# A graph-and-mixer layer on one core: mixer over 37 groups of edges, one-hots in eight pieces, gate matrix and joining on VectorE, dense experts in blocks of 128 rows

**Profiler page.** The page is one execution under the profiler, slowest core; times in us unless marked ns, Lnnn a source line. Parts: engine busy times, 40 slices in busy tenths (PEclk is TensorE's granted clock), DMA queues, the critical chain, the costliest instruction groups (busy, mean ns, idle before and its releaser), DMA issues. The chain is left out here.

```text
span 1579.4 us, 26074 instructions
## 1 busy us (share of the span) xinstructions
PE 1266.5 (80%) x7477; PEld 1064.2 (67%) x7477; DVE 606.2 (38%) x1655; ACT 312.8 (20%) x845; POOL 766.8 (49%) x727
## 2 busy tenths in 40 slices
PE   4936866858898989888159999999966736999977
PEld 3634656656777868588039989899845625888864
DVE  5642343552414232324843332333435871121115
ACT  2510200003111120202022322232313121212211
POOL 1157566677767677610315555555521013555543
PEclk9967977679998999995559999999968557999995
DMA  5084222433323233302037889877670204666659
GB/s 125 6 281 122 61 79 78 138 94 104 91 87 98 84 87 94 88 23 82 1 120 242 259 271 322 255 254 242 198 162 10 69 12 156 211 206 215 213 152 237
DMA packets 141656, 222.23 MB, mean 141 GB/s; under 512 B 18440, under 2 KB 90530, under 8 KB 141591
## 3 DMA queue, kind: packets, MB, share of 16 engines
q1 hardware_dynamic: 107627, 136.82, 28.3%
q0 software_dynamic: 32880, 84.30, 18.2%
q10 hardware_dynamic: 1084, 0.28, 0.1%
HBM read 189.32 MB, written 37.55 MB: 144 GB/s over the span
## 5 line engine op out<-in xcount | busy, mean ns | idle before, releaser
L626 POOL DMA_INDIRECT graph_rows<-scaled_nodes,src_idx x391 | 412.3, 1054 | 185.5 <-issue 110.9
L994 PE MATMUL graph_psum<-graph_hot,graph_rows 128*128 128x128 f32 x1568 | 218.6, 307 | 27.2 <-DVE graph_hot L720 18.6
L994 PEld LDWEIGHTS graph_psum<-graph_hot,graph_rows 128*128 128x128 f32 x1568 | 213.1, 221 | 34.8 <-DVE graph_hot L720 21.3
L1536 PE MATMUL graph_experts_psum<-graph_experts_xT,graph_experts_w1s 128*128 128x128 f32 x1360 | 167.9, 277 | 4.7 <-DMA graph_experts_w1s<-in_gnn_w 4.4
L1536 PEld LDWEIGHTS graph_experts_psum<-graph_experts_xT,graph_experts_w1s 128*128 128x128 f32 x1360 | 159.9, 193 | 6.9 <-DVE graph_experts_xT L1454 4.7
L1546 PE MATMUL graph_experts_psum<-graph_experts_w2s,graph_experts_hidden 128*128 128x256 f32 x672 | 159.0, 380 | 0.7 <-ACT graph_experts_hidden L1504 0.7
L1428 POOL DMA_INDIRECT graph_pairs<-graph_experts_y,graph_experts_y_idx x84 | 87.1, 1037 | 125.7 <-DVE graph_experts_x_idx L1458 90.0
L1504 ACT ACTIVATE graph_experts_hidden<-graph_experts_psum,graph_experts_b1T 128x128 f32<-128x128 f32 x340 | 96.9, 368 | 223.0 <-PE graph_experts_psum L1536 222.6
L732 DVE TENSOR_SCALAR graph_base_bc<-graph_base_bc 128x1 f32<-128x1 f32 x49 | 7.5, 154 | 330.5 <-PE graph_psum L994 310.1
L1546 PEld LDWEIGHTS graph_experts_psum<-graph_experts_w2s,graph_experts_hidden 128*128 128x128 f32 x672 | 121.3, 191 | 13.8 <-issue 0.9
L1420 POOL DMA_INDIRECT graph_experts_x<-graph_tokens,graph_experts_x_idx x90 | 90.1, 1001 | 57.5 <-DVE graph_experts_x_idx L1458 31.3
(11 more groups left out here) (459 smaller groups left out, 1597.5 us busy)
## 6 DMA issues: line engine op xcount, KB each, us to landing
graph_experts_w1s<-in_gnn_w SPq DMA_DIRECT2D x64, 512.0 KB, 4.9
graph_experts_w2s<-in_gnn_w SPq DMA_DIRECT2D x64, 512.0 KB, 4.8
dense_experts_w1s<-in_ffn_W SPq DMA_DIRECT2D x29, 512.0 KB
dense_experts_w2s<-in_ffn_W SPq DMA_DIRECT2D x29, 512.0 KB, 3.9
graph_rows<-scaled_nodes,src_idx POOLq DMA_INDIRECT x391, 2.8
graph_pairs<-graph_blank SPq DMA_DIRECT2D x1, 5600.0 KB
graph_combine_y<-graph_pairs SPq DMA_DIRECT2D x5, 1120.0 KB
dense_combine_y<-dense_pairs SPq DMA_DIRECT2D x5, 1120.0 KB
```

The costliest lines, as they stand in the source:

```text
L626: nc.gpsimd.indirect_dma_start(out=rows[:, GC * n + c, :], out_offset=None, in_=a.h_dram[:, :], in_offset=bass.IndirectOffsetOnAxis(ap=a.s ...
L994: done = nc.tensor.matmul(seg[:, c * W:(c + 1) * W], rows[:, GC * (g % RING) + e, c * 128:(c + 1) * 128], hot[:, e, :], start=e == 0, stop ...
L1536: done = nc.tensor.matmul(up_ps[v][:, j * W * B:(j + 1) * W * B], w1s[:, n, c, j * 128:(j + 1) * 128], xT[:, v, c, :], start=c == 0, stop= ...
```

**Starting point.**

| what | value |
|---|---|
| median of 3 runs | 1581.91 us (1579.99 to 1585.97) |
| profiled execution, its own time | 1581.21 us |
| its span in the profile | 1579.4 us |
| mean granted clock of TensorE | 0.854 |
| PE busy | 1266.5 us (80%) |
| DVE busy | 606.2 us (38%) |
| ACT busy | 312.8 us (20%) |
| POOL busy | 766.8 us (49%) |

**Task.**

```python
xn = layernorm(x)
# graph layer with 64 experts
h = xn * rsqrt(clip(deg_out, 1))[:, None]
m = segment_sum(h[src], dst, 3125) * rsqrt(clip(deg_in, 1))[:, None]
g = m @ W_gc + b_gc + xn @ W_res + b_res
core = moe(g)            # top 2 of 64 experts: gelu(t @ w1 + b1) @ w2 + b2, gates by softmax of the two logits
y = g + core
gnn = batch_norm(y)      # over the nodes
# mixer: low-rank attention (8 heads), then a feed-forward of 1024 with residuals
a = layernorm(xn) @ Wx + bx
fx = attention(a) @ Wo + bo + xn
mix = gelu(layernorm(fx) @ W1 + b1) @ W2 + b2 + fx
x = x + gnn + mix
# dense experts: the top 2 of 8 by softmax, hidden 512
x = x + sum_e gate_e * (gelu(layernorm(x) @ W1_e + b1_e) @ W2_e + b2_e)
```

**Change tried.** The one-hot of a group is built by eight instructions, one for each 128 edges, instead of one. The mixer's five parts stand beside groups 11 to 18, 19 to 25, 26 to 33, 34 to 40 and 41 to 47; the count batches stand beside groups 4 to 8, three each from group 5 on, and the degree and own-node work beside groups 9 and 10. The gate matrix is built on VectorE at the start of the combine from the one-hots of the routing, which are kept for it; the join with the nodes is on VectorE. The column sums of the graph's combine open and close with their own matmuls. The dense experts run in blocks of 128 rows with four sets of weights.

```diff
+MIX_AT = (11, 19, 26, 34, 41, 48)
-CUTS = {..., E_FFN: Cut(E_FFN, wide=2, unroll=2)}
+CUTS = {..., E_FFN: Cut(E_FFN, wide=1, unroll=4)}

                 def mark_nodes(base, nodes):
-                    nc.vector.scalar_tensor_tensor(
-                        hot[:], r.row[0:TE, 0:W].unsqueeze(1).broadcast_to([TE, GC, W]), base,
-                        nodes.broadcast_to([TE, GC, W]), ALU.add, ALU.is_equal).then_inc(s["unit_ready"], 1)
+                    for c in range(GC):
+                        done = nc.vector.tensor_scalar(hot[:, c, :], r.row[0:TE, 0:W], base, nodes(c), ALU.add, ALU.is_equal)
+                    done.then_inc(s["unit_ready"], 1)

# VectorE's order (TensorE's follows it)
-                for n in range(7):
-                    mark(2 * n)
-                    mark(2 * n + 1)
-                    segment(4 + n)
+                mark(0)
+                mark(1)
+                segment(4)
+                for n in range(4):
+                    for x in range(3):
+                        mark(2 + 3 * n + x)
+                    segment(5 + n)
                 keep_degree()
-                segment(11)
                 scale_own_nodes(range(0, 4))
-                segment(12)
+                segment(9)
                 scale_own_nodes(range(4, 7))
...
+                added_up_to(9)
+                add_own_nodes(range(0, 7))
                 dve.wait_ge(s["blanked"], 32)
                 stage_q(0)
-                segment(15)
+                segment(10)
                 keep_q(0)
-                segment(16)
                 add_biases()
                 for g in range(NG):
-                    first = 17 + 6 * g
+                    first, last = MIX_AT[g], MIX_AT[g + 1]
...
# TensorE's mixer
                 for g in range(NG):
-                    first = 17 + 6 * g
+                    first, last = MIX_AT[g], MIX_AT[g + 1]
+                    longer = last - first - 7
                     segment(first)
                     attention(g)
                     segment(first + 1)
...
                     turn_h2(g)
                     pe.wait_ge(s["h2T_kept"], U * g + U)
-                    up(g, range(0, 3))
+                    up(g, range(0, 2 - longer))
                     segment(first + 2)
-                    up(g, range(3, 6))
+                    up(g, range(2 - longer, 4 - longer))
                     segment(first + 3)
-                    up(g, range(6, 8))
+                    up(g, range(4 - longer, 6))
+                    if longer:
+                        segment(first + 4)
+                        up(g, range(6, 7))
+                    segment(last - 3)
+                    up(g, range(6 + longer, 8))
                     down(g, (0,))
-                    segment(first + 4)
+                    segment(last - 2)
                     down(g, (1, 2))
...
# route: GpSimd
-                nc.gpsimd.tensor_tensor(part[:], hot[0][:], pick(q.gates, 0), ALU.mult).then_inc(s["gates_spread"], 1)
-                nc.gpsimd.tensor_tensor(rank[:], hot[1][:], pick(q.gates, 1), ALU.mult).then_inc(s["gates_spread"], 1)
-                pool.wait_ge(s["gates_spread"], 2)
-                nc.gpsimd.tensor_tensor(q.logits[:], part[:], rank[:], ALU.add).then_inc(s["gates_spread"], 1)

# combine
-            @block.gpsimd
-            def _(pool):
+            @block.vector
+            def _(dve):
+                nc.vector.tensor_tensor(q.logits[:], q.hot[0][:], gate_of(0), ALU.mult).then_inc(s["spread"], 1)
+                nc.vector.tensor_tensor(of_one[:], q.hot[1][:], gate_of(1), ALU.mult).then_inc(s["spread"], 1)
+                dve.wait_ge(s["spread"], 2)
+                nc.vector.tensor_tensor(q.logits[:], q.logits[:], of_one[:], ALU.add).then_inc(s["spread"], 1)
                 for g in range(NG):
...
-                    pool.wait_ge(s["second"], U * (g + 1))
-                    nc.gpsimd.tensor_tensor(home[:, at, :], home[:, at, :], total[:, at, :], ALU.add).then_inc(s["joined"], 1)
...
+                    dve.wait_ge(s["second"], U * (g + 1))
+                    nc.vector.tensor_tensor(home[:, at, :], home[:, at, :], total[:, g % 2], ALU.add).then_inc(s["joined"], 1)
```

More of the change, by code:

```diff
@@ L64, in __init__ @@
         self.blocks = self.loads * wide
-CUTS = {E_GNN: Cut(E_GNN, wide=1, unroll=4), E_FFN: Cut(E_FFN, wide=2, unroll=2)}
+CUTS = {E_GNN: Cut(E_GNN, wide=1, unroll=4), E_FFN: Cut(E_FFN, wide=1, unroll=4)}
 @contextmanager
@@ L737, in segment @@
                             group = dve.snap(((j + 65 - count) >> 6).with_bounds(min_val=0, max_val=1) + g)
-                            mark_nodes(base_bc[:, ds(group, 1)], dst_t[:, :, ds(group, 1)])
+                            mark_nodes(base_bc[:, ds(group, 1)], lambda c: dst_t[:, c, ds(group, 1)])
                         else:
-                            mark_nodes(base_bc[:, g:g + 1], dst_t[:, :, g:g + 1])
+                            mark_nodes(base_bc[:, g:g + 1], lambda c: dst_t[:, c, g:g + 1])
                     dve.sem_inc(s["rows_free"], 1)
@@ L862, in _ @@
                 group_tables()
-                mark_nodes(base_bc[:, 0:1], dst_t[:, :, 0:1])
+                mark_nodes(base_bc[:, 0:1], lambda c: dst_t[:, c, 0:1])
                 key_maximum()
@@ L900, in _ @@
                         stage_q(g + 1)
-                    segment(first + 2)
-                    segment(first + 3)
-                    segment(first + 4)
+                    for n in range(first + 2, last - 1):
+                        segment(n)
                     if g + 1 < NG:
                         keep_q(g + 1)
-                    segment(first + 5)
+                    segment(last - 1)
                     add_mix(g)
-                segment(EG - 2)
                 segment(EG - 1)
@@ L1093, in _ @@
                 attention_state()
-                own_nodes(range(0, 2))
+                own_nodes(range(0, 1))
                 segment(2)
-                own_nodes(range(2, 4))
+                own_nodes(range(1, 3))
                 segment(3)
[L1098 to L1104, removed]
+                own_nodes(range(3, 5))
+                count_halves(0)
+                count_halves(1)
+                segment(4)
+                own_nodes(range(5, 7))
+                for n in range(4):
+                    for x in range(3):
+                        count_halves(2 + 3 * n + x)
+                    segment(5 + n)
                 spread_degrees()
-                segment(11)
                 broadcast_degrees(range(0, 4))
-                segment(12)
+                segment(9)
                 broadcast_degrees(range(4, 7))
-                segment(13)
-                segment(14)
                 turn_q_of(0)
-                segment(15)
-                segment(16)
-                pe.wait_ge(s["weights_in"], 32)
+                segment(10)
                 for g in range(NG):
-                    first = 17 + 6 * g
+                    first, last = MIX_AT[g], MIX_AT[g + 1]
+                    longer = last - first - 7
                     segment(first)
@@ L1120, in _ @@
                     segment(first + 1)
+                    if g == 0:
+                        pe.wait_ge(s["weights_in"], 32)
                     turn_h2(g)
                     pe.wait_ge(s["h2T_kept"], U * g + U)
-                    up(g, range(0, 3))
+                    up(g, range(0, 2 - longer))
                     segment(first + 2)
-                    up(g, range(3, 6))
+                    up(g, range(2 - longer, 4 - longer))
                     segment(first + 3)
-                    up(g, range(6, 8))
+                    up(g, range(4 - longer, 6))
[4 more added lines that the diff above has]
+                    up(g, range(6 + longer, 8))
                     down(g, (0,))
-                    segment(first + 4)
+                    segment(last - 2)
                     down(g, (1, 2))
@@ L1145, in route @@
 def route(nc, name, r, q, experts, cap, dense):
-    names = "passed step act_step pe_step top_found id_found chosen marked placed halves_ready halves_free gated gates_spread counted hi_ready rows_ready rows_kept"
+    names = "passed step act_step pe_step top_found id_found chosen marked placed halves_ready halves_free counted hi_ready rows_ready rows_kept"
     cut = CUTS[experts]
@@ L1158, in route @@
             top_s, top_id_s = sb("top_s", [T, NT, 8]), sb("top_id_s", [T, NT, 8], U32)
-        hot = [sb(f"hot{v}", [T, NT, E], BF16) for v in range(2)]
+        hot = q.hot
         both = sb("both", [T, NT, E], BF16)
@@ L1260, in _ @@
                 then(nc.vector.tensor_scalar(slot[:], slot[:], -1.0, None, ALU.add))
-                nc.vector.tensor_tensor(q.gates[:], q.gates[:], fits[:], ALU.mult).then_inc(s["gated"], 1)
+                then(nc.vector.tensor_tensor(q.gates[:], q.gates[:], fits[:], ALU.mult))
                 for ins in round_to_whole(nc, slot_hi[:], slot[:].rearrange("p i n -> p (i n)"), 1.0 / B, -(B / 2 - 0.5) / B):
```

(31 more changed lines are left out.)

**Outcome.** The edit saved 2.4% of the run time.

The changed kernel took 1544.73 us (median of 4 runs, 1541.55 to 1545.48) against 1582.3 us for the kernel before (median of four runs, the three of the table above and one more): a ratio of 0.9757, 95% interval 0.9733 to 0.978. It is 37.6 us faster, where 17 were forecast. Its profiled execution took 1545.24 us and its span is 1543.4 us, at a mean granted clock of 0.848; PE is busy 1243.6 us (81%), DVE 734.9 (48%), ACT 327.4 (21%) and POOL 715.1 (46%). On the chip of the first four experiments the kernel before ran at two levels, seven runs at 1562 to 1568 us and six at 1578 to 1583; only a trace of the upper kind (1581.21 us) was kept, so what is read against it holds for that kind.

A forecast was written before the change was run, and what follows sets the result against it. The prediction took TensorE to bound the graph stage once the mixer runs, and the dense experts. Graph stage -4, graph's routing -5, combines -2 and dense experts -6 made about -17 us: 1565 us, range 1542 to 1590.

The forecast's parts named there:

- 4 in the graph stage: Graph stage: moved groups cost 32 us, stretches left behind shrink by 42, one-hots cost 6; sum about -4 us.
- 7 in routing and combines: Graph's routing: VectorE loses GpSimd as neighbour, -5 us; both combines: join on VectorE, gate matrix ahead of the first, -2 together.
- 6 in the dense experts: Dense experts, TensorE-bound: 28 loads (205 us) become 52 blocks (198) or 56 (213); with shorter start and end, -6 us.
- stretches left behind: Graph stage, outside the mixer: shrink by an estimated 42 us, because degree and own-node work stays between fewer groups.
- what the eight pieces would cost: Graph stage one-hot: 1.8 to 2.4 us instead of 1.28, hidden beside the mixer; 6 us charged in twelve groups without it.
- the third term: Graph stage: seven groups moved into the mixer cost about 3.7 us of matmuls each, with gaps 4.5, so some 32 us more.
- The block's price: Dense experts: 3.81 us for a 128-row block, from the graph's experts, 26 matmuls a block and 682 in 100 us.
- The strongest way to the other side: One-hot takes 3.3 us in most groups' wait and dense experts need 56 blocks: about 1598 us; chance of slower 0.19.

The follow-up runs named there:

- first four experiments: Changed kernel with, in turn: one-hot in one instruction, 1523.75 us; old graph-stage order, 1582.53; dense loads of 256 rows, 1557.9; dense weights fetched for each block, 1548.97.

**Why the prediction was wrong.**

The forecast was 17 us faster, as 4 in the graph stage, 7 in routing and combines, 6 in the dense experts. The side was right; measured were 37.6 us, and 1544.7 us lies at the low end of the stated range. By the spans of the two traces the graph stage gave 15.4 us, the two routings 9.2, the dense experts 10.4 and the combines 0.3, so the graph stage holds the largest part of the miss, 11.4 us.

**The main cause** of the measured outcome is the new order of the graph stage, in which the mixer starts six groups earlier. With the one-hot built by one instruction and the new order, the stage ended at 679.8 us against 713.6: the order brings 33.8 us. The eight pieces of the one-hot take 18.4 of them back, so the change as a whole has 15.4 us here. With the old order and the pieces, and all else as changed, the kernel took 1582.5 us and was no faster than before (ratio 1.0068), in spite of the gains elsewhere. With the new order and the one instruction it took 1523.75 us.

**The step that failed** is the sizing of two terms in the graph stage's sum: what the stretches left behind by the moved groups would shrink by (42 us, measured 62), and what the eight pieces would cost (6 us, measured 18.4). The two errors have opposite signs, so part of each was hidden: with the third term, +32 (measured 28.5), the forecast 32 - 42 + 6 = -4 became 28.5 - 62.3 + 18.4 = -15.4.

- Seven groups moved beside the mixer were said to cost 32 us there. With the one-hot in one instruction the mixer's stretch grew from 352.9 to 381.4 us: 28.5, 4.1 us a group. This term was nearly right, and so was its reason: at the mixer TensorE is the limit (349 us busy of 381), and a group costs little more than its own matmuls, 3.74 us at the higher clock.
- The stretches left behind were said to shrink by 42 us, 6 for each of the seven groups. With the one-hot in one instruction they shrank by 53.5 us ahead of the mixer (the first group beside it ended at 296.4 us against 349.9), where six groups fewer stand, and by 8.8 behind it, where one fewer stands: 62 together, 9 a group. The counting, the same 12 batches beside four groups in place of six, fell from 81.2 to 60.3 us; the degree and own-node work with its three groups in place of seven fell from 77.7 to 49.1. The forecast left too much time for this side work once fewer groups stood beside it. How the time of a stretch divides between a group and the side work beside it no run shows.
- The pieces were priced at 6 us for the groups without the mixer, at 1.8 to 2.4 us a one-hot. The price of one was right (2.41 us), and beside the mixer they do hide (1.5 us over 37 groups). But ahead of the mixer they cost 16.1 us over some eleven groups, about 1.5 each, more than the 1.1 by which a one-hot grew. TensorE waits longer, its granted clock in the counting groups is 0.65 against 0.75 with the one instruction, a mix of its two levels of 1.2 and 2.4 GHz, and the matmuls of a counting group take 6.4 us in the mean in place of 5.6. The forecast charged half a us a group for the wait and nothing for the clock that falls behind it.

**Routing and combines** were put at -5 and -2. Three VectorE operations that took 2.88, 2.81 and 3.48 us beside GpSimd's gate matrix take 0.19, 0.19 and 0.51 without it: the graph's routing fell by 8.0 us. The forecast counted two of the three; with the gate matrix put back on GpSimd the routing took 61.2 us again, as before (61.1). The combines gave next to nothing (-0.8 and +0.5 us): in the graph's, the gate matrix at its head costs 2.5 us, as the same run showed, and takes back most of the 3.3 us that the rest of the change there brings. The Trainium skill, on its page "SBUF — State Buffer", section "Who interferes with whom", says that VectorE and GpSimd share one pair of ports, that an instruction which needs the pair holds it to its end, and that the other engine is fully blocked meanwhile; it names VectorE instructions in a two-port mode, or with two inputs from SBUF beside a GpSimd instruction that reads SBUF, as those that need it. The trace agrees: a 50-column operation of VectorE that began 0.05 us after a GpSimd operation of 2.88 us lasted 2.88 us itself, and 0.19 us without that neighbour; in which mode it ran no run shows.

**The dense experts** were put at -6 by the right mechanism: TensorE-bound, 28 loads of 256 rows become 52 blocks of 128. The block's price was read from the graph's experts, 3.81 us; here it is 3.70, and the run fell from 201.6 to 192.0 us. The start, from the bias to the first results, got 7.3 us shorter, more than the forecast held: the first rows are transposed 5.7 us after the bias in place of 9.7, and with loads of 256 rows put back the start took 21.0 us again. But the end got 6.5 us longer, where a gain was forecast: after its last scatter GpSimd's queue drains for 9.05 us in place of 1.05, and all engines wait for it. Fewer fetches of weights are no part of the gain in the run: with every block's weights fetched anew it took the same 192.0 us, and with loads of 256 rows and kept weights 201.6.

**The strongest way to the other side** was a one-hot of 3.3 us in the wait of most groups, with 56 blocks in the dense experts. The one-hot took 2.41 us and did stand in the wait, but only ahead of the mixer; 52 blocks ran. Its cost was outweighed by the order.

What stays open: why GpSimd's drain is 9.05 us with blocks of 128 rows and 1.05 or 1.86 us with loads of 256. It is neither the copies of weights nor the fourfold loop, and no bytes move in it. Not tried was the new order alone in the kernel before; the pieces were taken out of the changed kernel instead. The 33.8 us of the order come from two traces that need not be from one chip; with the pieces in both kernels, traces from one chip gave 34.0 and 36.2 us.

**What to carry to other kernels.**

Work that waits on a chain of small steps (gather, one-hot, matmul, add) belongs beside the stage that fills TensorE: there a group cost 4.1 us, little more than its matmuls, while ahead of it six groups fewer, with the side work drawn together between the rest, were worth 53.5 us. Where such a chain still stands alone, its VectorE step is paid more than once, in the wait and in the clock that falls in it (1.5 us for a step that grew by 1.1), so look at it there before it is split: the pieces alone cost 18.4 us of what the order had won. Price a stage's two ends apart from its run: here they were -7.3 and +6.5 us beside -9.6.

**What the runs showed of the hardware.**

- Eight VectorE operations of 128 columns with two scalars from memory took 2.41 us in a row where one of 1024 columns took 1.28; a single one lasts 333 ns at the least and 344 in the median, and one of 256 columns 409 in the mean.
- In the counting groups a gather's issue on GpSimd took 0.95 us alone, 1.64 us beside the one-hot in one instruction, and up to 3.90 us where VectorE operations with two inputs followed one another without a gap. Beside the eight pieces it stayed at 0.95 us.
- Full DMA did not slow the dense experts' matmuls: 283 in 40 us at 352 GB/s, against 281 at 98 GB/s.
- The drain of GpSimd's queue at a block's end can outlast the data by far: 9.05 us, with no bytes moved in the last 7.8 of them.
